# Threshold passes drawn apart on VectorE, and the normalising of the probabilities moved behind the rank on GpSimd

## What was changed

On GpSimd the two releases of S and E are taken out of `normalise` and stay at the head of the step as `probs_kept`; the four multiplications of `normalise` go behind both additions of `below` and behind `rank_rows`. On VectorE the step's head goes from maxima of the second attention, both halves of the threshold pass, maxima, sizes, to: first half of the threshold pass, maxima of the second attention, sizes, second half, maxima.

```diff
--- before.py
+++ after.py
@@ -535,12 +535,15 @@
                 pool.tensor_tensor(threshold[:, :], moved[:, :], neg_t_next[:, :], ALU.subtract).then_inc(threshold_ready, 1)
                 pool.sem_inc(pool_did, -seq.reset())
 
-            def normalise(m):
+            def probs_kept():
 
                 pool.wait_ge(kept_ready, 1)
                 pool.sem_inc(kept_ready, -1)
                 pool.sem_inc(S_free, 1)
                 pool.sem_inc(E_free, 1)
+
+            def normalise(m):
+
                 for h in range(2):
                     for t, (c0, c1) in enumerate(COLS):
                         u = 2 * h + t
@@ -629,7 +632,7 @@
 
             def step(it, n, on):
                 if live(it, n, -1):
-                    normalise(n - 1)
+                    probs_kept()
                 if "A" in on:
                     below(n, 0)
                 if live(it, n, 1):
@@ -637,6 +640,8 @@
                 if "A" in on:
                     below(n, 1)
                     rank_rows()
+                if live(it, n, -1):
+                    normalise(n - 1)
                 if n == STEPS - 1 and "F" in on:
                     spread_keys(0)
                 if n == 0 and "B" in on:
@@ -1217,15 +1222,16 @@
                 got = {}
                 if live(it, n, 2):
                     scores_copied()
+                if "A" in on:
+                    count_above(n, 0)
                 if "B" in on:
                     max1_of()
+                if live(it, n, 2):
+                    sum_sizes(n + 2)
                 if "A" in on:
-                    count_above(n, 0)
                     count_above(n, 1)
                 if live(it, n, 1):
                     maxima(n + 1)
-                if live(it, n, 2):
-                    sum_sizes(n + 2)
                 if "A" in on:
                     upper_eight(0, got)
                 given = []
```

## The program it belongs to

```python
dots = jnp.einsum('bhid,bhjd->bhij', q, k) * SCALE
dots = jnp.einsum('bhij,hk->bkij', dots, pre_proj)
dots = jnp.where(causal[None, None], mask_value, dots)
kth = jax.lax.top_k(dots, TOPK)[0][..., -1:]
dots = jnp.where(dots < kth, mask_value, dots)
attn = jax.nn.softmax(dots, axis=-1)
attn = jnp.einsum('bhij,hk->bkij', attn, post_proj)
out = jnp.einsum('bhij,bhjd->bhid', attn, v)
...
x = _layernorm(x + _L0_attn_ref(...))      # attention with 64 kept scores
x = _layernorm(x + _L0_ffn_ref(...))       # channel mix
x = _layernorm(x + _L1_attn_ref(...))      # attention with rotary positions
x = _layernorm(x + _L1_ffn_ref(...))       # 8 experts, one per token
```

## Baseline

| | before |
|---|---|
| median of 3 runs | 4634.11 us (4628.21 to 4642.57) |
| profiled execution, its own time | 4620.06 us |
| its span | 4618.3 us |
| VectorE (DVE) busy | 3890.5 us, 84% |
| TensorE (PE) busy | 3956.3 us, 86% |
| ScalarE (ACT) busy | 3095.9 us, 67% |
| GpSimd (POOL) busy | 2541.2 us, 55% |
| mean granted TensorE clock | 0.819 |

### Its profile

The page is one execution under the profiler, slowest core; times in us unless marked ns, Lnnn a source line. Parts: engine busy times, 40 slices in busy tenths (PEclk is TensorE's granted clock), DMA queues, the critical chain, the costliest instruction groups (busy, mean ns, idle before and its releaser), DMA issues. The chain is left out here.

```text
span 4618.3 us, 100200 instructions
## 1 busy us (share of the span) xinstructions
PE 3956.3 (86%) x23118; PEld 3441.6 (75%) x23118; DVE 3890.5 (84%) x13316; ACT 3095.9 (67%) x8940; POOL 2541.2 (55%) x5854
## 2 busy tenths in 40 slices
PE   7777989988898888898879888898988889888866
PEld 5456878877787787787768778787877777777755
DVE  2489999899999999999999999999999999999322
ACT  0467777777777777777667777777777777776322
POOL 0266665566656566556556665665566665656222
PEclk9888887788888888888888888888888888887655
DMA  1000000000000000000000000000000000000012
GB/s 35 4 4 4 4 17 5 16 18 16 17 16 18 16 17 6 16 17 16 17 15 17 16 7 16 17 16 17 16 17 17 17 6 16 16 17 15 15 51 90
DMA packets 53745, 80.40 MB, mean 17 GB/s; under 512 B 9308, under 2 KB 40418, under 8 KB 52996
## 3 DMA queue, kind: packets, MB, share of 16 engines
q1 hardware_dynamic: 48132, 64.79, 4.7%
q0 software_dynamic: 4864, 9.00, 0.6%
HBM read 64.78 MB, written 10.10 MB: 16 GB/s over the span
## 5 line engine op out<-in xcount | busy, mean ns | idle before, releaser
L548 POOL TENSOR_SCALAR Pr<-Pr,rsumA 128x192 f32<-128x192 f32 (+1 forms) x1024 | 520.4, 525 | 688.1 <-POOLq L541 685.6
L481 POOL TENSOR_TENSOR work<-work,S 128x512 f32<-128x512 f32 x512 | 656.3, 1282 | 224.7 <-POOLq L520 151.0
L962 DVE SCALAR_TENSOR_TENSOR work<-S,threshold,taken 128x192 f32<-128x192 f32 (+1 forms) x1024 | 738.0, 772 | 7.8 <-DVEq L960 7.8
L1452 PEld LDWEIGHTS pv_bank<-vals,E1T 128*128 128x128 f32 x4096 | 671.4, 256 | 15.5 <-issue 12.8
L1452 PE MATMUL pv_bank<-vals,E1T 128*128 128x9 f32 x4096 | 663.3, 300 | 2.9 <-PEq L1445 1.6
L704 ACT ACTIVATE PT<-bank 128x512 f32<-128x512 f32 x512 | 298.0, 600 | 534.2 <-ACTq L778 532.7
L1417 PE MATMUL acc_bank<-vals,PT 128*128 (+1 forms) x3072 | 576.3, 362 | 0.0
L1417 PEld LDWEIGHTS acc_bank<-vals,PT 128*128 128x128 f32 x3072 | 556.8, 277 | 0.0
L823 ACT ACTIVATE signs<-S,neg_t 128x192 f32<-128x192 f32 (+1 forms) x1024 | 510.9, 526 | 18.8 <-ACTq L819 18.6
L813 ACT ACTIVATE E<-S,neg_top 128x192 f32<-128x192 f32 (+1 forms) x1024 | 435.4, 498 | 107.2 <-ACTq L810 106.5
L823 ACT ACTIVATE signs<-S,fit 128x192 f32<-128x192 f32 (+1 forms) x1024 | 505.4, 500 | 0.7 <-ACTq L819 0.4
(11 more groups left out here) (223 smaller groups left out, 8380.4 us busy)
## 6 DMA issues: line engine op xcount, KB each, us to landing
wst<-experts_dram SPq DMA_DIRECT2D x70, 578.0 KB, 4.1
vals<-experts_dram SPq DMA_DIRECT2D x10, 578.0 KB, 4.2
xs<-sorted_dram SPq DMA_DIRECT2D x70, 65.0 KB
xload<-L_attn_x_dram SPq DMA_DIRECT2D x32, 128.0 KB, 2.1
xres<-L_attn_x_dram SPq DMA_DIRECT2D x32, 128.0 KB, 2.1
out_dram<-yout,ids_i POOLq DMA_INDIRECT x80, 2.4
sorted_dram<-xrow,slot_i POOLq DMA_INDIRECT x64, 2.4
keys<-sorted_dram SPq DMA_DIRECT2D x10, 65.0 KB, 2.4
```

The costliest lines, as they stand in the source:

```text
L481: pool.tensor_tensor(work[:, h, :], work[:, h, :], S[n % AHEAD][:, h, :], ALU.add).then_inc(below_ready, 1)
L548: last = pool.tensor_scalar(probs, probs, rsumA[m % 2][:, u:u + 1], 1.0, ALU.mult, ALU.mult)
L962: last = dve.scalar_tensor_tensor(out=work[:, h, c0:c1], in0=S[n % AHEAD][:, h, c0:c1], scalar=threshold[:, u:u + 1], in1=taken[:, 0:1].br ...
L1452: last = pe.matmul(pv[:, t, h, :], E1T[i][:, jt, t, :], vals1[:, jt, h, :], start=(jt == 0), stop=(jt == T - 1))
```

## A guess before measuring

VectorE was taken to bound the 16.3 us step; 1.0 us a step removed from threshold passes, less 0.2 for normalising, was put at 0.75 net, 190 us over 256 steps: 4634 to 4444, predicted as 4445 us, between 4360 and 4590.

## On the chip

Change in run time: -5.7%.

The kernel after takes 4363.07 us (median of 4 runs, 4360.81 to 4376.54) against 4631.16 us before (4 runs): ratio 0.9427, 95% interval 0.9412 to 0.9442. It is 268 us faster; the forecast was 4445 us, between 4360 and 4590.

The account below looks back on a forecast made before the run.

Parts of the forecast that it names:

- VectorE bounds the step, with TensorE next: Middle of the kernel, 16.3 us a step: VectorE busy 2744 us of 3000, TensorE 2643 at a granted clock of 0.84.
- the excess of the threshold pass over the same operation elsewhere: L962 costs 777 ns a pass against 484 at L1055; four a step are 1.17 us too dear, beside GpSimd's work.
- 1.0 of 1.17 us a step: Share of the threshold passes' excess at the step's head that the forecast took the change to remove.
- the second half's passes meet only GpSimd's small corrections: Second half of the threshold pass after the change: GpSimd beside it does only corrections of 0.2 us each.
- the move of the normalising costs 0.2 us a step in other VectorE work: The 1.95 us of normalising falls behind the rank, beside two-operand batch work in about half the steps; estimated 0.2 us.
- The forecast's 0.75 us a step: Net gain claimed for each of 256 steps, 190 us in all, taking 4634 to 4444 us.
- its own two terms: 1.0 us a step removed from the threshold passes, against 0.2 us a step lost to the moved normalising.
- the later exponentials need no charge: First half's maxima, exponentials and transposes come about 1 us later; rank over 1 us earlier, TensorE idle 1.9 us a step.
- The strongest way to a slower kernel: Later exponentials delay TensorE's chain 0.9 us a step, VectorE waits, 0.4 us lost, near 4740 us; chance of slower 0.10.

## Afterwards

### Why the prediction was right, and which of its terms was off

The kernel went from 4631.16 to 4363.07 us, and the main cause of these 5.7% is shown. VectorE bounds the step of this kernel, and its threshold passes (a comparison and a multiplication with two tensor operands in SBUF, four a step) were held for as long as a GpSimd instruction that reads SBUF was running. Drawing the two halves apart and putting GpSimd's normalising behind the rank took most of the meetings away: the passes of a step fell from 2.90 to 1.91 us. Over the two profiled executions, whose spans differ by 244 us, the passes' busy time fell by 243 us (738.0 to 495.4); the medians lie 268 us apart. With a GpSimd addition put back over the first half's passes the kernel took 4604.6 us, 242 of the 268 us lost again. With a GpSimd fill of the same 1.27 us in its place, which delays GpSimd about as much but reads nothing, it took 4387.87 us: the delay of GpSimd's chain costs 25 us, and the rest is the hold.

The page "SBUF — State Buffer" of the Trainium skill, section "Who interferes with whom", states this rule: a VectorE instruction with two SBUF inputs contends with a GpSimd instruction that reads SBUF, and not with one that only writes it. The runs agree: the wide pass took 1.56 us beside the addition and 0.55 us beside the fill.

Point by point:

- That VectorE bounds the step, with TensorE next: right. After the change VectorE is busy 2743 of 3000 us again. With 0.73 us a step (188 us in all) of reductions added, which GpSimd does not slow, VectorE's busy time rose by 137 us over the span and the kernel's time by 138.
- That the excess of the threshold pass over the same operation elsewhere (777 against 484 ns) is what can be won, and that GpSimd's work is its reason: right. The forecast took 1.0 of 1.17 us a step as removed; the rows give 0.99. It had the second half's passes meet only GpSimd's small corrections; its narrow pass still met the addition in 45 of 256 steps, where GpSimd was late, and took 0.57 us in the mean instead of 0.41.
- That the move of the normalising costs 0.2 us a step in other VectorE work: this is the term that was mis-sized. All of VectorE's other work together came out nearly even: over the whole span VectorE's busy time fell by 236.0 us and the passes' by 242.6, so the rest rose by 6.6 us, 0.03 us a step. The new meetings' cost was nearly made up by old ones that went away. These are two groups of the kernel after, VectorE's groups between 1000 and 4000 us, and the second of them beside GpSimd:

```profile
L1218 DVE TENSOR_TENSOR qT<-rope 64x256 f32<-64x256 f32 x48 | 24.6, 512 | 0.8
L1152 DVE TENSOR_SCALAR taken_up<-backlog,longest 128x9 f32<-128x9 f32 x48 | 49.6, 1033 | 1.7
```

```profile
1817.53 1.89 POOL L580 TENSOR_TENSOR keys<-kT,routing 64x1024 f32<-64x1024 f32 x1
1817.65 1.80 DVE L1152 TENSOR_SCALAR taken_up<-backlog,longest 128x9 f32<-128x9 f32 x1
...
1820.62 0.27 DVE L1152 TENSOR_SCALAR taken_up<-backlog,longest 128x9 f32<-128x9 f32 x1
```

Before, the first group had a mean of 927 ns and the second of 245. GpSimd widens the keys twice in eight steps, 1.89 us each time. One of the two used to fall on the first group, where every other instruction took 1.43 us, and one now falls on the second, where every other instruction takes 1.80 us.
- The forecast's 0.75 us a step was 0.05 less than its own two terms give (1.0 - 0.2). Measured: 1.07 in the stretch (16.30 - 15.23), 0.99 from the passes and 0.08 from idle time (1.39 to 1.31 us a step), and by the medians 268 us over 256 steps, 1.05 a step. 0.75 x 256 made 190 us; 268 were measured. The kernel ended only 3 us above the lower end of the range (4363 against 4360): the mechanism was right, but that the size stayed inside the range was close.
- That the later exponentials need no charge, since TensorE has idle time: right in its outcome. VectorE finds the maxima of the second layer's attention some 0.8 us later in the step (2431.49 against 2430.67 us in the timeline), and ScalarE's wait ahead of the exponentials that need them doubled (71.9 to 155.4 us over the span), and TensorE's idle time still fell, from 1.94 to 1.65 us a step. The strongest way to a slower kernel, in which this chain makes VectorE wait and 0.4 us a step is lost (4740 us), did not come.
- What neither half of the change could do alone: VectorE's order alone took 4515.25 us (116 of 268 us) and GpSimd's order alone 4601.33 us (30 of 268 us). With the old GpSimd order the first half's passes meet the normalising and the second half's narrow one the first addition (0.97 us instead of 0.41), and with the old VectorE order the second half's wide pass meets the addition (over 1.5 us instead of 0.55 in every step). The two gains make 146 us; the other 122 come only when both are there.

### What to carry to other kernels

Compare the mean of one instruction with the same operation and shape elsewhere in the same profile; if it is dearer, look in the timeline at what GpSimd did in that interval before you call the instruction slow. On the engine that bounds the step, place instructions with two SBUF operands where GpSimd waits or only writes, and put reductions, maxima and reads from PSUM beside GpSimd's reads. Change both engines' orders together: here either alone gave less than half.

### What the runs showed of the hardware

- A VectorE pass that meets a GpSimd read isn't slowed in proportion: in the cases looked at it ended a short time after the GpSimd instruction did, and that time differed by pass. The wide pass ended 0.34 to 0.35 us after it (1.56 us in place of 0.55 beside the added 1.48 us addition), the narrow one 0.23 us after it (1.56 us in place of 0.41 in the kernel after), and the comparison of 128x9 elements 0.03 us. It goes the other way too: GpSimd's first correction (128x4) took 417 ns in the mean before and 220 ns after.
- The start that the profile gives does not tell which of the two gets ahead: with GpSimd's order alone, a wide pass recorded 0.60 us ahead of the addition still ended 0.35 us behind it. It began in the second half of a DMA issue of GpSimd. Whether the issue held it isn't settled: in the kernel after, a wide pass that began 0.05 us into such an issue kept its 0.55 us.
- Work with one tensor operand can be held as well: the comparison of 128x9 elements, which also reads one value for each row from SBUF, took 1.80 us beside GpSimd's widening of the keys and 0.27 us without it. The Trainium skill's page "SBUF — State Buffer", section "Who interferes with whom", names `tensor_scalar` among the operations that can take the ports shared with GpSimd, when their operands meet its conditions; reductions, which it says never do on this chip, kept 1.27 us beside the addition here.
- TensorE was busy 14.4 us a step at a granted clock of 0.84 before and 13.6 us at 0.87 after. The clock isn't the cause of the gain: with the addition put back it was 0.86 and the kernel took 4604.6 us, and with the fill it was 0.88, above the kernel after, and the kernel took 4387.87 us. Why the granted clock rose is not settled.
